# Message stage of a graph network: steps of two groups, one-hots side by side in DRAM, records of a lane in fours

**Profiler page.** The page is one execution under the profiler, slowest core; times in us unless marked ns, Lnnn a source line. Parts: engine busy times, 40 slices in busy tenths (PEclk is TensorE's granted clock), DMA queues, the critical chain, the costliest instruction groups (busy, mean ns, idle before and its releaser), DMA issues.

```text
span 2083.4 us, 71339 instructions
## 1 busy us (share of the span) xinstructions
PE 1572.4 (75%) x22274; PEld 1289.2 (62%) x22274; DVE 1604.7 (77%) x6896; ACT 1037.2 (50%) x2930; POOL 1221.4 (59%) x1506
## 2 busy tenths in 40 slices
PE   3596888988988899988899368647777666767761
PEld 2364666766666667666676357646666666666661
DVE  8686888988888888888888421248888887787876
ACT  0032566666666656656566334005555555555550
POOL 0067777777777777777777740006555555555550
PEclk9999878778788777888777579879888898888885
DMA  9832566666676666766767788436776777667761
GB/s 382 333 94 72 145 182 185 174 191 177 170 197 173 177 178 177 189 174 176 187 169 192 235 269 271 189 93 178 192 197 188 189 195 190 186 181 190 194 180 24
DMA packets 450238, 387.26 MB, mean 186 GB/s; under 512 B 220280, under 2 KB 417034, under 8 KB 450052
## 3 DMA queue, kind: packets, MB, share of 16 engines
q1 hardware_dynamic: 415732, 328.81, 57.5%
q10 hardware_dynamic: 7200, 33.95, 4.1%
q0 software_dynamic: 27120, 22.03, 3.5%
HBM read 221.94 MB, written 162.64 MB: 185 GB/s over the span
## 4 chain that ended last, share of the span: by engine, by line
DMA 24%; PE 17%; POOL 13%; SPq 9%; issue 8%; DVE 4%; ACT 2%; POOLq 0%; DVEq 0%; ACTq 0%
DMA arena<-hot_dram 14%; POOL records L599 13%; PE banks L941 5%; DMA adj_dram<-edges_or_nodes 4%; DMA records<-rec_r,pos_r 3%; SPq L544 3%; PE banks L894 2%; DMA turned_dram<-edges_or_nodes 2%; SPq L542 2%; PE banks L944 2%; PE banks L954 2%; PE banks L896 1%; PE banks L857 1%; ACT edges_or_nodes L670 1%; PE banks L956 1%
## 5 line engine op out<-in xcount | busy, mean ns | idle before, releaser
L599 POOL DMA_INDIRECT records<-rec_r,pos_r x810 | 825.5, 1019 | 356.6 <-issue 228.1
L941 PE MATMUL banks<-arena 125*128 125x81 bf16 x3900 | 317.0, 219 | 185.5 <-DMA arena<-hot_dram 183.0
L941 PEld LDWEIGHTS banks<-arena 125*128 125x128 fp8e4 x3900 | 225.7, 104 | 210.3 <-DMA arena<-hot_dram 206.9
L1221 DVE TENSOR_TENSOR keys_or_work<-iota_g,kcur 128x1024 bf16<-128x1024 bf16 x325 | 211.6, 693 | 164.6 <-DMA hot_dram<-keys_or_work 130.4
L620 POOL TENSOR_TENSOR meta_or_parts<-room_or_got,meta_or_parts 128x196 bf16<-128x196 f32 x325 | 218.2, 671 | 204.3 <-ACT meta_or_parts L732 197.5
L670 ACT ACTIVATE edges_or_nodes<-banks 128x1024 fp8e4<-128x1024 bf16 x325 | 314.6, 1020 | 38.6 <-DMA turned_dram<-edges_or_nodes 28.9
L614 POOL TENSOR_TENSOR room_or_got<-room_or_got 128x128 f32<-128x128 f32 x325 | 149.5, 460 | 250.2 <-ACT room_or_got L719 249.0
L944 PE MATMUL banks<-arena 125*128 125x32 bf16 x3900 | 293.9, 186 | 0.0
L1143 DVE SCALAR_TENSOR_TENSOR same<-brow_r,room_r,earlier 128x128 bf16<-128x128 f16 x810 | 280.0, 346 | 0.0
L857 PE MATMUL banks<-ident,keys_or_work 128*128 128x128 bf16 x2600 | 228.1, 257 | 33.4 <-ACT edges_or_nodes L670 33.2
L665 ACT ACTIVATE edges_or_nodes<-banks 128x512 bf16<-128x512 f32 (+1 forms) x163 | 96.5, 592 | 307.2 <-DMA adj_dram<-edges_or_nodes 275.0
(11 more groups left out here) (187 smaller groups left out, 3232.2 us busy)
## 6 DMA issues: line engine op xcount, KB each, us to landing
arena<-turned_dram SPq DMA_DIRECT2D x325, 128.0 KB, 2.4
arena<-hot_dram SPq DMA_DIRECT2D x325, 128.0 KB, 2.5
hot_dram<-keys_or_work SPq DMA_DIRECT2D x162, 256.0 KB
turned_dram<-edges_or_nodes SPq DMA_DIRECT2D x162, 256.0 KB
records<-blank ACTq DMA_DIRECT2D x50, 663.0 KB, 19.1
arena<-records SPq DMA_DIRECT2D x325, 102.0 KB, 2.4
arena<-adj_dram SPq DMA_DIRECT2D x39, 832.0 KB, 7.9
brow_r<-bucket_dram SPq DMA_DIRECT2D x162, 160.0 KB
```

The lines of the kernel that those rows point to most:

```text
L599: pool.indirect_dma_start(records, bass.IndirectOffsetOnAxis(ap=pos_r[:, r, c:c + 1], axis=0), rec_r[:, r, c, :], None).then_inc(stored[r] ...
L941: nc.tensor.matmul(got_ps(n)[:, t, 0:TW], hot_t[0:L, u, 1, t, :], t3[:, p, j * TW:(j + 1) * TW], start=(p == 0), stop=(p == 2), skip_group ...
L1221: V.tensor_tensor(hot[:, g, :, :, :], iota_g[:, :, :].rearrange("p (o l) s -> p o l s", o=1).to_broadcast([LANES, 2, LANES, GROUP]), keys. ...
```

**Starting point.**

- time, median of 3 runs: 2065.86 us (2065.45 to 2066.03)
- the profiled execution: its time, its span: 2085.09 us, 2083.4 us
- busy: TensorE, VectorE, GpSimd, ScalarE: 1572.4, 1604.7, 1221.4, 1037.2 us
- queue of the loads and stores, share of 16 DMA engines: 57.5%
- chain that ended last: DMA, TensorE, GpSimd: 24%, 17%, 13%

**Computes.**

```python
def _L1_gnn_ref(h, edge_index, edge_attr, distances, atom_z, node_mult, ...):
    src, dst = (edge_index[0], edge_index[1])
    gate = silu(edge_attr @ W1.T + b1) @ W2.T + b2
    ei = emb[atom_z[src]]
    ej = emb[atom_z[dst]]
    gate = gate + sum(ei * (ej @ adaptW.T), axis=-1, keepdims=True)
    cw = where(distances < CUTOFF, 0.5 * (cos(pi * distances / CUTOFF) + 1.0), 0.0)
    mj = node_mult[dst]
    msg = gate * h[dst] * (cw * mj)[:, None]
    agg = segment_sum(msg, src, num_segments=N)
    tot = segment_sum(mj, src, num_segments=N)
    agg = agg / clip(tot, 1e-08, None)[:, None]
    x = h + agg
    ...  # layer norm with gamma and beta
x = layernorm(x + _L0_gnn_ref(src, dst, x))      # two layers of neighbour sums
x = layernorm(x + _L1_gnn_ref(x, ...))
```

**Patch.** The messages go in steps of two groups (`octet`), followed in the order of the pair of source blocks `q`, then of the destination block `j`, so that the sums of only two source blocks are open at a time. Each ScalarE, GpSimd and VectorE instruction of the stage covers two groups. Both one-hots of a group lie side by side in `ones_dram`, and the four records of a lane lie together, so a group is loaded by two transfers instead of three. There are 8 buffers; a scatter is one matmul of 147 columns instead of 98 and 49. In the sorting stage the position of a record is computed for the new order of the records, with one more small VectorE operation for a batch.

```diff
-BUFS = 7
-GOTS = 3
+BUFS = 8
+PARTS = 4
...
-        hot_dram = dram("hot_dram", (LANES, ALL * GROUP * LANES), BF16)
-        turned_dram = dram("turned_dram", (LANES, ALL * GROUP * LANES), BF16)
+        ones_dram = dram("ones_dram", (LANES, ALL * 2 * GROUP * LANES), BF16)
...
-        msg = meta_or_parts[:, 0:4 * GROUP * AW].rearrange("p (u s f) -> p u s f", u=4, s=GROUP)
-        part = meta_or_parts[:, 4 * GROUP * AW:10 * GROUP * AW].bitcast(BF16).rearrange("p (u s j f) -> p u s j f", u=4, j=3, s=GROUP)
+        msg = meta_or_parts[:, 0:3 * 2 * GROUP * AW].rearrange("p (u s f) -> p u s f", u=3, s=2 * GROUP)
...
+        ones_w = carve(LANES, BUFS * GROUP * LANES).rearrange("p (u c) -> p u c", u=BUFS)
+        ones_pair = ones_w.bitcast(BF16)
+        hot_s = ones_w.bitcast(BF16)[:, :, 0:GROUP * LANES].rearrange("p u (l s) -> p u l s", s=GROUP)
+        hot_t = ones_w.bitcast(F8)[:, :, 2 * GROUP * LANES:].rearrange("p u (a s l) -> p u a s l", a=2, s=GROUP)
+        part = carve(LANES, PARTS * 2 * GROUP * 3 * AW // 2, BF16).rearrange("p (u s j f) -> p u s j f", u=PARTS, s=2 * GROUP, j=3)
...
+        def place_of(n):
+            return n // NB, n % NB
+        def src_block(q, j, s):
+            return j if q == GROUPS - 1 and s % 2 else q + GROUPS * (s % 2)
+        def octet(m):
+            return range(2 * m, min(2 * m + 2, ALL))
+        def got_ps(m):
+            of = len(octet(m))
+            both_banks = banks[:, 512 * (4 + m % 2 * 2):512 * (4 + m % 2 * 2 + of)].rearrange("p (u c) -> p u c", u=of)
+            return both_banks[:, :, 0:GROUP * GW].rearrange("p u (s w) -> p u s w", w=GW)
+        def by_group(tile):
+            return tile.rearrange("p (u s) f -> p u s f", s=GROUP)
+        def couple_ps(q):
+            return bank(q % 2, LANES, 2 * 3 * AW).rearrange("p (a j f) -> p a j f", a=2, j=3)
+        def extra_ps(j):
+            return bank(2 + j // 10, LANES, AW, j % 10 * AW) if j < 20 else bank(0, LANES, AW, 3 * AW + (j - 20) * AW)
+        def extras_ps(b):
+            return bank(2 + b, L, 10 * AW).rearrange("p (r f) -> p r f", f=AW) if b < 2 else bank(0, L, 5 * AW, 3 * AW).rearrange("p (r f) -> p r f", f=AW)
...
-            by_pair = records[0:SLOTS * LANES, :].rearrange("(q l s) c -> l q (s c)", l=LANES, s=2)
+            by_group_of = records[0:SLOTS * LANES, :].rearrange("(n l s) c -> l n (s c)", l=LANES, s=GROUP)
...
-                wait(sp, S["part_used"], n - BUFS + 1)
-                sp.dma_start(rec_s[:, u, :, :].rearrange("p (q s) c -> p q (s c)", s=2),
-                             by_pair[:, n * PAIR_G:(n + 1) * PAIR_G, :]).then_inc(recs_in[u], 16)
-                sp.dma_start(hot_t_pair[:, u, :], turned_dram[:, n * GROUP * LANES:(n + 1) * GROUP * LANES]).then_inc(recs_in[u], 16)
-                sp.dma_start(hot_s[:, u, :, :].rearrange("p l s -> p (l s)"),
-                             hot_dram[:, n * GROUP * LANES:(n + 1) * GROUP * LANES]).then_inc(recs_in[u], 16)
+                q, j = place_of(n)
+                at = j * GROUPS + q
+                wait(sp, S["part_used"], n // 2 - BUFS // 2 + 1)
+                sp.dma_start(ones_pair[:, u, :], ones_dram[:, at * 2 * GROUP * LANES:(at + 1) * 2 * GROUP * LANES]).then_inc(recs_in[u], 16)
+                sp.dma_start(rec_s[:, u, :, :].rearrange("p s c -> p (s c)"), by_group_of[:, at, :]).then_inc(recs_in[u], 16)
...
+            def multiply(m):
+                u, of = m % 2, len(octet(m)) * GROUP
+                pool.wait_ge(S["got_copied"], m + 1)
+                wait(pool, S["added"], m - 1)
+                nc.gpsimd.tensor_tensor(prod[:, u, 0:of, :], got[:, u, 0:of, 0:EMB], got[:, u, 0:of, EMB:2 * EMB], ALU.mult).then_inc(S["prod_made"], 1)
...
+            def copy_got(m):
+                u, of = m % 2, len(octet(m)) * GROUP
+                act.wait_ge(S["got_done"], m + 1)
+                wait(act, S["prod_made"], m - 1)
+                nc.scalar.activation(by_group(got[:, u, 0:of, :]), got_ps(m)[:, :, :, AW:GW], ACT.Copy).then_inc(S["got_copied"], 1)
+            def make_hi(m):
+                of = len(octet(m)) * GROUP
+                act.wait_ge(S["msg_made"], m + 1)
+                wait(act, S["part_used"], m - PARTS + 1)
+                nc.scalar.activation(part[:, m % PARTS, 0:of, 0, :], msg[:, m % 3, 0:of, :], ACT.Copy).then_inc(S["hi_made"], 1)
+            def make_mid(m):
+                of = len(octet(m)) * GROUP
+                act.wait_ge(S["rest_made"], m + 1)
+                nc.scalar.activation(part[:, m % PARTS, 0:of, 1, :], rest[:, m % 2, 0:of, :], ACT.Copy).then_inc(S["mid_made"], 1)
+            for m in range(OCTETS + 2):
+                if m < OCTETS:
+                    copy_got(m)
+                if 1 <= m <= OCTETS:
+                    make_hi(m - 1)
+                if m >= 2:
+                    make_mid(m - 2)
...
-            def gather(n):
-                u, j = n % BUFS, n // GROUPS
-                pe.wait_ge(recs_in[u], 48 * (n // BUFS + 1))
-                wait(pe, S["msg_made"], n - GOTS + 1)
-                for t in range(GROUP):
-                    b = src_block(n, t)
-                    for p in range(3):
-                        nc.tensor.matmul(got_ps(n)[:, t, 0:TW], hot_t[0:L, u, 1, t, :], t3[:, p, j * TW:(j + 1) * TW],
-                                         start=(p == 0), stop=(p == 2), skip_group_check=True)
-                    for p in range(3):
-                        last = nc.tensor.matmul(got_ps(n)[:, t, TW:GW], hot_t[0:L, u, 0, t, :], s3[:, p, b * EMB:(b + 1) * EMB],
-                                                start=(p == 0), stop=(p == 2), skip_group_check=True)
+            clear_sums(range(2, 4))
+            def gather(m):
+                wait(pe, S["msg_made"], m - 1)
+                for i, n in enumerate(octet(m)):
+                    u = n % BUFS
+                    q, j = place_of(n)
+                    pe.wait_ge(recs_in[u], 32 * (n // BUFS + 1))
+                    for t in range(GROUP):
+                        b = src_block(q, j, t)
+                        for p in range(3):
+                            nc.tensor.matmul(got_ps(m)[:, i, t, 0:TW], hot_t[0:L, u, 1, t, :], t3[:, p, j * TW:(j + 1) * TW],
+                                             start=(p == 0), stop=(p == 2), skip_group_check=True)
+                        for p in range(3):
+                            last = nc.tensor.matmul(got_ps(m)[:, i, t, TW:GW], hot_t[0:L, u, 0, t, :], s3[:, p, b * EMB:(b + 1) * EMB],
+                                                    start=(p == 0), stop=(p == 2), skip_group_check=True)
                 last.then_inc(S["got_done"], 1)
-            def scatter(n):
-                u, v = n % BUFS, n % 4
-                pe.wait_ge(S["part_made"], n + 1)
-                for t in range(GROUP):
-                    sums = sums_of(src_block(n, t), AW)
-                    nc.tensor.matmul(sums, hot_s[:, u, :, t], part[:, v, t, 0:2, :].rearrange("p j f -> p (j f)"),
-                                     start=False, stop=False, skip_group_check=True)
-                    last = nc.tensor.matmul(sums[:, AW:2 * AW], hot_s[:, u, :, t], part[:, v, t, 2, :],
-                                            start=False, stop=False, skip_group_check=True)
+            def scatter(m):
+                v = m % PARTS
+                pe.wait_ge(S["part_made"], m + 1)
+                for i, n in enumerate(octet(m)):
+                    u = n % BUFS
+                    q, j = place_of(n)
+                    if j == 0:
+                        wait(pe, S["couple_read"], q - 1)
+                        clear_sums([q % 2])
+                    for t in range(GROUP):
+                        mine = part[:, v, GROUP * i + t, :, :]
+                        if q == GROUPS - 1 and t % 2:
+                            for p in range(3):
+                                last = nc.tensor.matmul(extra_ps(j), hot_s[:, u, :, t], mine[:, p, :], start=False, stop=False, skip_group_check=True)
+                        else:
+                            last = nc.tensor.matmul(couple_ps(q)[:, t % 2, :, :], hot_s[:, u, :, t], mine, start=False, stop=False, skip_group_check=True)
+                    if j == NB - 1 and i == 0 and len(octet(m)) == 2:
+                        last.then_inc(S["couple_done"], 1)
                 last.then_inc(S["part_used"], 1)
-            for n in range(ALL + 4):
-                if n < ALL:
-                    gather(n)
-                if n >= 4:
-                    scatter(n - 4)
+                if j == NB - 1:
+                    pe.wait_ge(S["part_used"], m + 1)
+                    pe.sem_inc(S["couple_done"], 1)
+            for m in range(OCTETS + 3):
+                if m < OCTETS:
+                    gather(m)
+                if m >= 3:
+                    scatter(m - 3)
...
+                    second(V.scalar_tensor_tensor(extra, rank, 2.0, first, ALU.mult, ALU.add))
```

(145 more changed lines are left out.)

1 line of the change is left out of this document (removed).

**Estimate beforehand.** The prediction took the bare load delay in each message step as the bound: 163 x 6.2 = 1011 us against 643 us, 368 us more, other parts near zero, giving 2430 us, range 2310 to 2560.

**Outcome.** Slower: a run takes 25.1% more time than it did.

The changed kernel takes 2586.69 us (median of 4 runs, 2583.67 to 2588.51) against 2065.95 us before: a ratio of 1.251, 95% interval 1.2484 to 1.2536. It is 521 us slower.

A forecast was written before the change was run, and what follows sets the result against it.

The forecast's parts named there:

- The step that was right: Message stage: step m's load waits for the scatter of step m-4, directly ahead of its gather; delay bare in 163 steps.
- the size of one round: Message stage: load delay 4.1 us, then second group's gather and scatter; about 6.2 us a step against 3.96 for two groups.
- The landing: Message stage loads: each lands 2.4 us after its issue, part of the 4.1 us from scatter to last landing.
- The gather and the scatter: TensorE in the message stage, after the last landing: second group's gather 0.88 us, scatter 0.5 to 0.9 us.
- The first issue: Message stage loads: the first issue begins 0.26 us after the scatter ends.
- the 643 us of the old stage: Message stage before the change: 325 groups at 1.98 us of TensorE, the base for the 368 us added.
- The rival that fell: Message stage, raised with the experiments: gather with two PSUM steps waits for the message of two steps before; no chance given.
- The case held out as the other side: Message stage: loads hide, VectorE sets at most 3.2 us for two groups, 522 us; about 1945 us; chance of faster 0.08.
- The parts put near zero: Outside the message loop: extra small VectorE operation per sorting batch and shorter sum at the end, near zero together.
- the 137 us of waiting for a one-hot load: Message stage before the change: the gather's first matmul idles 137 us for a one-hot load, read in 490 us.

**Why the direction was right and the size too small.**

**The main cause, shown.** The changed kernel is 521 us slower because its loads have no lead, that is, none is under way while TensorE works on an earlier step. Eight buffers are four steps; TensorE's order puts the scatter of step m-4, which frees the buffers, directly ahead of the gather of step m, which needs the loads that go into them. Each of 163 steps so contains the whole delay of its loads, 7.05 us a step against 3.94 us for two groups before. The chain that ended last in this stage is 48.5% landing of records and holds no work of VectorE. Raising the buffers of the changed kernel from 8 to 12, and nothing else, brought it from 2586.7 to 1938.1 us, 0.9345 of the kernel before; 10 buffers gave 2025.8 us in one run. Lowering the buffers of the kernel before from 7 to 5, which takes its lead in the same way, brought it from 2072.4 to 3088.3 us (one run). With 12 buffers the changed kernel is 6.5% faster than the kernel before with its 7. How much of that more buffers would have given the old kernel alone, no run shows; with 7 its gather idled 137 us for loads in 450 us of the stage, and the chain that ended last there was already 47% landing of one-hots.

**The step that was right.** The prediction read the loop from the waits: load behind the scatter of four steps before, that scatter directly ahead of the gather, nothing to run meanwhile. The trace shows this order in each step, with 3.5 us of idle TensorE.

**The step that failed: the size of one round.** The prediction added 0.26 us to the first issue, 1.41 us for the issues, 2.4 us to land, 0.88 us for the last gather and 0.5 to 0.9 us for the scatter, 5.5 to 5.9 us, and made it 6.2 us with an allowance for longer transfers and stalls. The step took 7.05 us, and 0.85 us x 163 = 139 us are most of the 157 us by which 2586.7 us lies above the forecast of 2430 us; they alone carry it past the upper end of the range, 2560 us. The means of 139 steps on the timeline (1450 to 2450 us) show where: 0.03 us to the first issue, 1.32 us for the issues, 3.46 us from the last issue to the second group's gather, 1.19 us for that gather and 1.12 us for the scatter, 7.12 us in all. (The shortest of these steps, the one from 1902.47 us, took 6.74 us.)

- The landing was the largest miss, 3.46 us where 2.4 us were added. The 2.4 us were the median of loads of 102 to 128 KB, 358 KB to a group. Four loads of 716 KB in all now leave together: medians of 2.8 and 3.0 us in this stage. With the kernel before at five buffers, where 358 KB leave together, the last one lands in 2.2 us. That the bytes ahead in the same burst make the difference is the likely reading; no run changed only the size of the burst.
- The gather and the scatter were the next, 2.3 us together where 1.4 to 1.8 us were added. The 0.88 us were read from a gather that ran while the clock rose (0.82 between 1705.50 and 1707.20 us); the one before it in the same trace, from 1704.08 us, took 1.17 us with a clock of 0.50. The gaps that the lost lead opens brought the clock of the stage from 0.85 to 0.57, most of the time at the lower of the two levels (1.2 GHz). Filling the gaps with matmuls of zeros lifted the clock to 0.89, brought gather and scatter to 1.8 us, lengthened the issues by 0.2 us and gave back 67 us, 0.4 us a step. So the slower clock is a consequence of the bare delay and a minor share of the 3.1 us by which the step grew.
- The first issue came sooner than the 0.26 us added. Those held the end of the issue ahead of it, which ran until 1707.30 us; a queue that has nothing to do issues 0.03 us behind the scatter.
- About 19 us more came from the base: the 643 us of the old stage were read in an execution of 2085.09 us and taken off the median of 2066 us. In which stage these 19 us lie no trace shows.

**The rival that fell.** Another reading was a loop through the gather's two PSUM steps: a gather must wait for the message of two steps before. The trace names VectorE's message as releaser of a third of the gather's idle time, which fits it. But the message named is not the one waited for. The gather of 1705.89 us is put down to the message of the step before it, which ended at 1705.88 us; the one that it waits for by the program was ready at 1698.66 us. The gather of 1905.61 us began before the message of the step before it was done, at 1905.92 us. That message is the one that the gather of 1912.43 us needs, 6.5 us later. And with 12 buffers, the same two PSUM steps took 3.09 us each. The name beside an idle time is inferred from what ended last; whether the engine waited for it stands in the program.

**The case held out as the other side.** The prediction put 1945 us on the case that the loads hide and VectorE sets the step. The kernel did not do this with 8 buffers; with 12 it took 1938.1 us, VectorE busy 276 of 300 us, at 3.09 us a step where the prediction had at most 3.2 us. What was in doubt was only the lead.

**The parts put near zero.** The stretch ahead of the message stage is 9 us shorter, the one behind it the same within 1 us. These are one execution of each kernel, and the one of the kernel before is 19 us above its median, so the 9 us are rough. Both sides of this were left unsized, and that was harmless. So was one reading: the 137 us of waiting for a one-hot load belong to 450 us of the stage (1550 to 2000 us), not to the 490 us of the window.

**What to carry to other kernels.**

When a step is made larger, count the buffers in steps again, and count what they hold: those waiting for their last reader, the one in use, and only what is left over is lead. Write down, for one load, the instruction that frees its buffer and the one that needs its data, and see what the engine does between them; if that is nothing, the step is issue plus landing plus the work behind it, whatever became cheaper elsewhere. When sizing a bare delay, take the landing of the whole burst and the engine's speed as it will be with the gaps in it.

**What the runs showed of the hardware.**

A VectorE subtraction or addition of two f32 tiles that lie in SBUF takes about twice as long, 1.07 to 1.15 us instead of 0.56 us, when it starts while GpSimd runs its own subtraction on SBUF. With eight buffers the addition (L1400) takes 0.558 us and the subtraction (L1410) 1.074 us; with twelve buffers the two have changed places. One step of the kernel with twelve buffers, on the timeline:

```profile
1702.36 0.57 DVE L1410 TENSOR_TENSOR room_or_got<-meta_or_parts,arena 128x392 f32<-128x392 f32 x1
...
1702.83 0.95 POOL L642 TENSOR_TENSOR arena<-room_or_got,arena 128x392 bf16<-128x392 f32 x1 [0.97 <-ACT arena L754]
...
1703.04 1.15 DVE L1400 TENSOR_TENSOR room_or_got<-arena,adcw 128x384 f32<-128x384 f32 x1
...
1704.18 0.73 POOL L636 TENSOR_TENSOR room_or_got<-room_or_got 128x256 f32<-128x256 f32 x1 [0.41 <-ACT room_or_got L741]
...
1704.23 0.56 DVE L1403 TENSOR_TENSOR meta_or_parts<-room_or_got,banks 128x392 f32<-128x392 f32 x1
```

With eight buffers, on the timeline of that kernel, it is the subtraction that meets GpSimd:

```profile
1903.33 0.90 POOL L642 TENSOR_TENSOR arena<-room_or_got,arena 128x392 bf16<-128x392 f32 x1
...
1903.58 1.08 DVE L1410 TENSOR_TENSOR room_or_got<-meta_or_parts,arena 128x392 f32<-128x392 f32 x1
...
1904.77 0.56 DVE L1400 TENSOR_TENSOR room_or_got<-arena,adcw 128x384 f32<-128x384 f32 x1
```

Whichever starts inside GpSimd's span is the long one, by about 0.5 us. The multiplication by a PSUM operand (L1403) stays at 0.56 us, also beside GpSimd's product (L636). The Trainium skill, page SBUF — State Buffer, section "Who interferes with whom", says that a VectorE instruction with two SBUF inputs contends with a GpSimd instruction that reads SBUF. The same page of the Trainium skill, section "SBUF: two separate sides", says that whichever of the two starts first keeps the shared ports for its whole instruction, and that the other fully blocks.

The trace agrees on who contends. Whether the loser blocks or only slows down shows in the kernel with ten buffers, where the starts vary. Between 1500 and 1800 us, 61 of VectorE's subtractions and additions started 0.01 to 0.27 us after an instruction of GpSimd; they took 1.04 to 1.25 us, and all ended 0.40 to 0.44 us behind GpSimd's recorded end, however early they had started. The other way round, GpSimd's subtraction, which takes 0.90 us when it starts first, took 1.05 to 1.27 us when it started 0.05 to 0.27 us after VectorE's, and ended 0.75 to 0.77 us behind it. So the second waits for the first, whichever it is, and saves only some 0.14 us of its own time (GpSimd's spans are rough in these records).
